# Reordering the rounds of the second cross-attention: output product first, transposes after the values

## What was changed

Nothing is computed differently; only order, waits and one PSUM region move.

- TensorE: the output product is first in the round, before the scores; the transposes of xn and xo come after the values and sums.
- The output product's PSUM region moves from bank 5 to bank 6, so two waits on the residual add before bank 5 is written again fall away, and the transposes wait for the residual add in their place.
- VectorE: the residual add stands before the statistics of the rows, the product o_t before the subtraction of the maximum.
- ScalarE: the two instructions for the reciprocal deviations go from the middle of the round to its end.

```diff
--- before.py
+++ after.py
@@ -669,7 +669,7 @@
         STEPS_2 = range(NT + LOGITS_2)
         NC = len(GCHUNKS)
         seen, seen_twice = NT, 2 * NT
-        q_ps, out_ps, o_ps, sums_ps = ps[:, 6, 2 * P:3 * P], ps[:, 5, P:2 * P], ps[:, 7, 0:P], ps[:, 7, P:2 * P]
+        q_ps, out_ps, o_ps, sums_ps = ps[:, 6, 2 * P:3 * P], ps[:, 6, 3 * P:4 * P], ps[:, 7, 0:P], ps[:, 7, P:2 * P]
         logit_2_ps = ps[:, 5, 0:E]
         scores_ps = ps[:, 0:GROUPS, 0:GK].rearrange("p g (h k) -> p g h k", k=NKEY)
         turn_banks = (4, 5, 4)
@@ -702,20 +702,21 @@
                     dve.wait_ge((s.y0, s.y1, s.y2, s.y3)[i_rows // TPB], 16)
                     nc.vector.scalar_tensor_tensor(base[:, i_rows, :], base[:, i_rows, :], coef[:, 0, i_rows:i_rows + 1],
                                                    res[:, i_rows, :], ALU.mult, ALU.add).then_inc(s.base, 1)
+                if i_out is not None:
+                    dve.wait_ge(s.pv, seen + i_out + 1)
+                    nc.vector.tensor_tensor(res[:, i_out, :], out_ps, base[:, i_out, :], ALU.add).then_inc(s.res, 1)
                 if i_rows is not None:
                     dve.wait_ge(s.base, i_rows + 1)
                     nc.vector.bn_stats(stats[:, i_rows % 2, :], base[:, i_rows, :]).then_inc(s.st_a, 1)
                 if i_out is not None:
-                    dve.wait_ge(s.pv, seen + i_out + 1)
-                    nc.vector.tensor_tensor(res[:, i_out, :], out_ps, base[:, i_out, :], ALU.add).then_inc(s.res, 1)
+                    dve.wait_ge(s.res, seen + i_out + 1)
+                    nc.vector.bn_stats(stats[:, 2 + i_out % 2, :], res[:, i_out, :]).then_inc(s.st_b, 1)
                 if i_rows is not None:
                     dve.wait_ge(s.st_a, seen + i_rows + 1)
                     if i_rows >= 4:
                         dve.wait_ge(s.xn, seen + i_rows - 3)
                     nc.vector.bn_aggr(mv[:, i_rows % 4, :], stats[:, i_rows % 2, :]).then_inc(s.mv_a, 1)
                 if i_out is not None:
-                    dve.wait_ge(s.res, seen + i_out + 1)
-                    nc.vector.bn_stats(stats[:, 2 + i_out % 2, :], res[:, i_out, :]).then_inc(s.st_b, 1)
                     dve.wait_ge(s.st_b, seen + i_out + 1)
                     if i_out >= 4:
                         dve.wait_ge(s.xo, seen + i_out - 3)
@@ -725,16 +726,17 @@
                     dve.wait_ge(s.scores, seen_twice + i + 1)
                     nc.vector.tensor_reduce(mx[:, :].rearrange("p (g h) -> p g h", g=GROUPS), scores_ps, AX.X,
                                             ALU.max).then_inc(s.max, 1)
+                i_values, = tiles(t, VALUES_2)
+                if i_values is not None:
+                    dve.wait_ge(s.rec, seen + i_values + 1)
+                    nc.vector.tensor_tensor(o_t[:, :], o_ps, sums_r[:, 1, :], ALU.mult).then_inc(s.o_t, 1)
+                if i is not None:
                     dve.wait_ge(s.max, seen + i + 1)
                     if i >= 1:
                         dve.wait_ge(s.exp, seen + i)
                     nc.vector.tensor_tensor(by_head(sub), scores_ps,
                                             spread(mx[:, :].rearrange("p (g h) -> p g h", g=GROUPS),
                                                    [P, GROUPS, GH, NKEY], 3), ALU.subtract).then_inc(s.sub, 1)
-                i_values, = tiles(t, VALUES_2)
-                if i_values is not None:
-                    dve.wait_ge(s.rec, seen + i_values + 1)
-                    nc.vector.tensor_tensor(o_t[:, :], o_ps, sums_r[:, 1, :], ALU.mult).then_inc(s.o_t, 1)
 
         def act_second_attention(act):
             s, L = att, LAYERS[1]
@@ -757,18 +759,6 @@
                     if i_router >= 2:
                         act.wait_ge(s.logit, seen + i_router - 1)
                     nc.scalar.copy(xo_t[:, i_router % 2, :], xo_ps).then_inc(s.xo_t, 1)
-                i_a, i_b = tiles(t, RSTD_A_2, RSTD_B_2)
-                slot = (t - 1) % 4
-                if i_a is not None or i_b is not None:
-                    if i_a is not None:
-                        act.wait_ge(s.mv_a, seen + i_a + 1)
-                    if i_b is not None:
-                        act.wait_ge(s.mv_b, seen + i_b + 1)
-
-                    both = slice(slot if i_a is not None else 4 + slot, 5 + slot if i_b is not None else 1 + slot, 4)
-                    nc.scalar.activation(rs[:, both, 0:1], mv[:, both, 1:2], ACT.Ln, bias=kc("eps")).then_inc(s.ln_a, 1)
-                    act.wait_ge(s.ln_a, seen + t)
-                    nc.scalar.activation(rs[:, both, 1:2], rs[:, both, 0:1], ACT.Exp, scale=-0.5).then_inc(s.rs_a, 1)
                 i, = tiles(t, VALUES_2)
                 if i is not None:
                     act.wait_ge(s.o, i + 1)
@@ -788,6 +778,18 @@
                     if c == 1 and i_query is not None:
                         act.wait_ge(s.q, i_query + 1)
                         nc.scalar.copy(q_t[:, i_query % 2, :], q_ps).then_inc(s.q_t, 1)
+                i_a, i_b = tiles(t, RSTD_A_2, RSTD_B_2)
+                slot = (t - 1) % 4
+                if i_a is not None or i_b is not None:
+                    if i_a is not None:
+                        act.wait_ge(s.mv_a, seen + i_a + 1)
+                    if i_b is not None:
+                        act.wait_ge(s.mv_b, seen + i_b + 1)
+
+                    both = slice(slot if i_a is not None else 4 + slot, 5 + slot if i_b is not None else 1 + slot, 4)
+                    nc.scalar.activation(rs[:, both, 0:1], mv[:, both, 1:2], ACT.Ln, bias=kc("eps")).then_inc(s.ln_a, 1)
+                    act.wait_ge(s.ln_a, seen + t)
+                    nc.scalar.activation(rs[:, both, 1:2], rs[:, both, 0:1], ACT.Exp, scale=-0.5).then_inc(s.rs_a, 1)
 
         def pool_second_attention(pool):
             s = att
@@ -817,17 +819,11 @@
                 last.then_inc(s.turned, 1)
 
             for t in STEPS_2:
-                i, i_router = tiles(t, QUERY_2, ROUTER_2)
-                if (i is not None or i_router is not None) and t > QUERY_2:
+                i, = tiles(t, OUT_2)
+                if i is not None:
+                    pe.wait_ge(s.o_t, i + 1)
                     pe.wait_ge(s.q_t, min(t - QUERY_2, NT))
-                if i is not None:
-                    pe.wait_ge(s.xn, seen + i + 1)
-                    nc.tensor.transpose(xn_ps, xn[:, i % 2, :], ident).then_inc(s.xn_turned, 1)
-                if i_router is not None:
-                    pe.wait_ge(s.xo, seen + i_router + 1)
-                    if i_router >= 1:
-                        pe.wait_ge(s.xo_t, seen + i_router)
-                    nc.tensor.transpose(xo_ps, xo[:, i_router % RING, :], ident).then_inc(s.xo_turned, 1)
+                    nc.tensor.matmul(out_ps, o_t[:, :], wqkvo1_sb[:, 3, :], start=True, stop=True).then_inc(s.pv, 1)
                 i, = tiles(t, SCORES_2)
                 if i is not None:
                     pe.wait_ge(s.q_t, i + 1)
@@ -841,14 +837,6 @@
                         last = nc.tensor.matmul(ps[:, g, 0:GK], q_t[rows_of[g], i % 2, :],
                                                 key_blk[rows_of[g], i // TPB, :], start=False, stop=True)
                     last.then_inc(s.scores, 1)
-                i, i_turned, i_logits = tiles(t, OUT_2, VALUES_2, LOGITS_2)
-                if i is not None:
-                    pe.wait_ge(s.o_t, i + 1)
-                    if i_logits is not None:
-                        pe.wait_ge(s.logit_out, seen + i_logits + 1)
-                    if i_turned is not None:
-                        pe.wait_ge(s.probs_t, seen_twice + i_turned * NC + 2)
-                    nc.tensor.matmul(out_ps, o_t[:, :], wqkvo1_sb[:, 3, :], start=True, stop=True).then_inc(s.pv, 1)
                 i, = tiles(t, VALUES_2)
                 if i is not None:
                     pe.wait_ge(s.probs_t, seen_twice + (i + 1) * NC)
@@ -866,7 +854,21 @@
                                                     stop=(c == NC - 1))
                     last.then_inc(s.o, 1)
                 i, i_router = tiles(t, QUERY_2, ROUTER_2)
-                i_turn, i_logits, i_out = tiles(t, SOFTMAX_2, LOGITS_2, OUT_2)
+                i_out, = tiles(t, OUT_2)
+                if i is not None or i_router is not None:
+                    if i_out is not None:
+                        pe.wait_ge(s.res, seen + i_out + 1)
+                    elif t > QUERY_2:
+                        pe.wait_ge(s.q_t, min(t - QUERY_2, NT))
+                if i is not None:
+                    pe.wait_ge(s.xn, seen + i + 1)
+                    nc.tensor.transpose(xn_ps, xn[:, i % 2, :], ident).then_inc(s.xn_turned, 1)
+                if i_router is not None:
+                    pe.wait_ge(s.xo, seen + i_router + 1)
+                    if i_router >= 1:
+                        pe.wait_ge(s.xo_t, seen + i_router)
+                    nc.tensor.transpose(xo_ps, xo[:, i_router % RING, :], ident).then_inc(s.xo_turned, 1)
```

(3 more changed lines are left out.)

## The program it belongs to

```python
x = x + jnp.tanh(g_ffn[0]) * _L0_ffn_ref(_layernorm(x), ...)
# second attention
q = einsum('bsd,hde->bhse', _layernorm(x), Wq)
k, v = ...                                   # from the context, 77 keys
scores = einsum('bhqe,bhke->bhqk', q, k) / sqrt(8)
scores = where(mask, -1e6, scores)
attn = softmax(scores, axis=-1)
out = einsum('bhqk,bhke->bhqe', attn, v)
x = x + jnp.tanh(g_xattn[1]) * (out.reshape(b, s, 128) @ Wo)
# then the router of the second mixture of experts
logits = _layernorm(x) @ Wr + br
```

## Where the time went without the edit

| what | value |
|---|---|
| median of the runs | 426.6 us |
| the profiled execution | 427.11 us |
| its span in the profile | 425.3 us |
| second attention in the trace | about 190 to 283 us |
| one full round (q_t copy at 237.94, next at 243.15) | 5.21 us |
| busy share over the whole span: PE, DVE, ACT, POOL | 78%, 62%, 47%, 49% |
| DVE L726, maximum over the keys, mean | 1412 ns |
| DVE L731, subtraction of the maximum, mean | 1442 ns |
| DVE L737, o_t, mean | 281 ns |
| ACT L749, exponential of the scores, mean | 1228 ns |
| ACT L779, reciprocal of the sums, mean | 310 ns |

### One profiled run, no edit

One profiled execution on the slowest core, in us unless ns is written; L12 is line 12 of the kernel. 1 busy time (PEld: TensorE's weight loads), 2 busy tenths in 40 slices (PEclk: granted clock), 3 DMA queues, 4 the chain that ended last, 5 costly groups with the idle time before them and its releaser, 6 DMA issues.

```text
span 425.3 us, 9272 instructions
## 1 busy us (share of the span) xinstructions
PE 331.6 (78%) x3034; PEld 278.1 (65%) x3035; DVE 262.5 (62%) x695; ACT 199.2 (47%) x538; POOL 208.8 (49%) x218
## 2 busy tenths in 40 slices
PE   1986999975699999638999999933599888888600
PEld 1564888853599999516677777721499777777500
DVE  2428999967455555248888877558466555554434
ACT  3455777746223233226888878726044323332121
POOL 1254687670757775431222221002567777777712
PEclk9988999996699999956999999965589999999955
DMA  6793000010111111087000000000011111111162
GB/s 207 288 372 91 7 20 20 27 32 1 43 38 45 49 43 39 32 285 210 7 16 14 15 15 15 15 19 1 25 49 54 49 49 56 49 49 49 52 195 109
DMA packets 19350, 29.27 MB, mean 69 GB/s; under 512 B 4349, under 2 KB 11313, under 8 KB 19185
## 3 DMA queue, kind: packets, MB, share of 16 engines
q1 hardware_dynamic: 14625, 19.60, 14.1%
q0 software_dynamic: 3968, 8.13, 6.0%
q10 hardware_dynamic: 720, 1.05, 0.7%
HBM read 21.56 MB, written 7.21 MB: 68 GB/s over the span
## 4 chain that ended last, share of the span: by engine, by line
PE 48%; POOL 21%; issue 12%; DVE 8%; DMA 5%; ACT 4%; SPq 0%; DVEq 0%; ACTq 0%; POOLq 0%
PE ps L1144 13%; POOL y_scratch L1094 7%; PE ps L1154 6%; PE ps L815 6%; POOL xg L1087 6%; POOL work L568 3%; PE ps L859 3%; PE ps L864 2%; POOL xn L579 2%; PE ps L841 2%; POOL xo L563 2%; PE ps L1067 2%; PE ps L851 2%; PE ps L333 2%; DMA y_scratch<-y_out,ids_put 1%
## 5 line engine op out<-in xcount | busy, mean ns | idle before, releaser
L1144 PE MATMUL ps<-xg_t,score_mat 128*128 128x128 f32 x680 | 91.8, 286 | 0.7 <-ACT xg_t L1169 0.3
L1144 PEld LDWEIGHTS ps<-xg_t,score_mat 128*128 128x128 f32 x680 | 84.5, 199 | 2.3 <-issue 0.9
L1094 POOL DMA_INDIRECT y_scratch<-y_out,ids_put x62 | 64.3, 1037 | 30.6 <-DVE y_out L1223 16.9
L1087 POOL DMA_INDIRECT xg<-xn_scratch,ids_get x62 | 61.1, 986 | 28.8 <-issue 17.1
L1154 PE MATMUL ps<-w_down,work 128*128 x496 | 65.3, 276 | 0.1
L1154 PEld LDWEIGHTS ps<-w_down,work 128*128 128x128 f32 x496 | 60.4, 192 | 0.3 <-issue 0.3
L1169 ACT COPY xg_t<-ps 128x128 f32<-128x128 f32 x62 | 16.5, 266 | 79.3 <-PE ps L1134 79.3
L1200 DVE COPY score_mat<-shared 128x512 f32 (+1 forms) x62 | 33.2, 538 | 18.0 <-issue 10.4
L1215 DVE TENSOR_TENSOR work<-ps,b_up 128x512 f32<-128x512 f32 x39 | 26.9, 689 | 25.5 <-PE ps L1144 25.4
L800 POOL TENSOR_SCALAR xn<-base,mv,rs 128x128 f32<-128x128 f32 x16 | 12.9, 809 | 53.6 <-ACT rs L771 53.6
L1134 PE MATMUL ps<-k_sb,xg 128*128 128x128 f32 x62 | 19.4, 313 | 18.4 <-DMA xg<-xn_scratch,ids_get 17.7
(11 more groups left out here) (194 smaller groups left out, 643.2 us busy)
## 6 DMA issues: line engine op xcount, KB each, us to landing
shared<-in_w SPq DMA_DIRECT2D x1, 4096.0 KB, 18.5
xn_scratch<-xo SPq DMA_DIRECT2D x32, 64.0 KB, 1.6
shared<-in_w SPq DMA_DIRECT2D x1, 2048.0 KB, 10.3
base<-y_scratch SPq DMA_DIRECT2D x6, 256.0 KB, 3.9
res<-in_x SPq DMA_DIRECT2D x1, 1024.0 KB, 7.2
xg<-xn_scratch,ids_get POOLq DMA_INDIRECT x62, 2.5
y_scratch<-y_out,ids_put POOLq DMA_INDIRECT x62, 2.3
wkv_sb<-in_wkv SPq DMA_DIRECT2D x1, 512.0 KB, 4.3
```

Source lines behind the costliest of these rows:

```text
L1087: pool.indirect_dma_start(xg[:, t % RING, :], None, xn_dram, bass.IndirectOffsetOnAxis(ap=ids_get[:, t:t + 1].bitcast(U32), axis=0)).then_ ...
L1094: pool.indirect_dma_start(y_dram, bass.IndirectOffsetOnAxis(ap=ids_put[:, j:j + 1].bitcast(U32), axis=0), y_out[:, j % RING, :], None).the ...
L1144: last = nc.tensor.matmul(bank[:, c % 4 * P:(c % 4 + 1) * P], w_slot[:, q, c * P:(c + 1) * P], xg_t[:, q, :], start=True, stop=True)
```

## A guess before measuring

The prediction took a TensorE-ScalarE loop to bound the second attention's 5.21 us rounds. A net 0.20 us more over some 13 rounds (+2.7 us) and +0.8 us in the last rounds gave 430.1 us, range 426.0 to 433.5.

## On the chip

The kernel now needs 0.7% more time.

The changed kernel takes 428.75 us (median of 9 runs, 427.29 to 430.39), the kernel before beside it 426.05 us (9 runs, 424.47 to 427.33). The ratio is 1.007, with a 95% interval of 1.0045 to 1.0096. The predicted time was 430.1 us.

The account below looks back on a forecast made before the run.

Parts of the forecast that it names:

- The loop through the late copies: TensorE-ScalarE loop, second attention: transposes leaving the front save 0.35 us; sums read 0.20 plus 0.35 us later; net +0.20 us per round.
- The loop through o_t and the subtraction: VectorE, second attention: o_t ahead makes the subtraction (1.44 us) wait for the reciprocal, and next scores for it; 5.45 us.
- The output product in front: TensorE, second attention: coming first, it removes VectorE's 0.70 us wait before the residual add, which does not close the loop.
- The count of rounds: Second attention: some 13 full rounds, at a net 0.20 us more each, give +2.7 us.
- The last rounds: End of second attention: late reciprocal deviations hold up VectorE's own normalizations, an estimated +0.8 us.
- The strongest way to the other side: Second attention: output-product wait limits, late transposes hide; up to 0.3 us less per round, 422.7 us; faster over 0.3%: 0.20.

## Looking back

### Why the prediction was right in its outcome and how its account fell short

**Slower, and by how much.** It forecast 430.1 us in a range of 426.0 to 433.5, and the kernel takes 428.75 us. The rise was forecast as 3.5 us and is 2.7 us.

**The main cause.** TensorE turns xn and xo behind the sums' products instead of ahead of the scores. ScalarE, in its own order, copies both before it reads the sums, so the read comes 1.57 us after the sums' products began instead of 0.90 us, and the reciprocal, the copies of the probabilities and the query copy follow it. When ScalarE was made to read the sums first, with the transposes still late, the round of 5.46 us fell to 5.02 and the kernel to 422.97 us. With the transposes put back ahead and all else new but the output product's bank and the wait that it needs, it took 421.03 us and 4.91 us a round. The Trainium skill, "TensorE: Matmul & The Clock Gate", section "Architectural detail: the array is 16× 32×32, not 1× 128×128", says that ScalarE and VectorE take their instructions strictly in order; the trace agrees: at 0.90 us after their products' start, as in the kernel before, the sums could have been read at 242.73, and ScalarE sits idle for the first copy until 243.08, makes both copies and reads the sums at 243.40.

**The loop through the late copies: mechanism right, size off.** The prediction had the transposes' departure from the front as a saving of 0.35 us, a first copy 0.20 us later than the sums' read had been and 0.35 us more for the two copies; net 0.20 us. The read moved by 0.67 us (0.90 to 1.57), not 0.55: the first copy comes 0.35 us later than the read would have, and the copies add 0.32 us. The saving was smaller than forecast: from the query copy to the sums' products it is 2.51 us with the transposes put back and 2.31 us with them late and the subtraction out of the way, 0.20 us for 0.35. Between the kernel with the transposes put back (4.91 us) and the changed one with the subtraction put ahead of o_t (5.36 us) the loop through the query copy differs by 0.45 us. That is what the late transposes cost there, and the term was less than half as large as it had to be.

**The loop through o_t and the subtraction: right.** The prediction had the subtraction wait for the reciprocal and made that loop 5.45 us. The round is 5.46 us, and the scores start 0.14 us after the subtraction's end. With o_t put back behind the subtraction the round is 5.36 us and the kernel takes 426.52 us. This loop closes the round only while the transposes are late: with them put back, VectorE has the same new order and the round is 4.91 us. And the forecast did not follow its own figure: 5.45 less 5.21 is 0.24 us a round, and it counted 0.20.

**The output product in front: the step that failed.** The prediction said that it removes VectorE's wait of 0.70 us, that this wait does not close the loop, and gave it nothing. Alone, with the bank and the waits that go with it, it makes the kernel 4.1 us faster (421.53 us for 425.6 beside it) and takes the round with router from 5.21 to 4.91 us. In these rounds the gain is on TensorE: a stop of 0.17 us ahead of the scores goes, and one of 0.31 us ahead of the logits becomes 0.20. VectorE's loop was close behind in them, at an estimated 5.03 us: from the output product's load at 244.84 to the subtraction's end at 249.00, then 0.11 us to the scores and 0.76 us from them to the next load. So without a shorter VectorE loop TensorE's savings could have brought about 0.18 us at most. In the rounds without router VectorE did close the loop. There, in the kernel before, the scores start 0.11 us after the subtraction's end (206.41 + 1.44 = 207.85, to 207.96):

```profile
206.41 1.44 DVE L731 TENSOR_TENSOR work<-ps,mx 128x1232 f32<-128x1232 f32 x1
...
207.96 0.13 PEld L838 LDWEIGHTS ps<-drop,kb_sb 1*128 1x128 bf16 x4 [0.29 <-issue]
...
209.29 0.29 DVE L710 TENSOR_TENSOR res<-ps,base 128x128 f32<-128x128 f32 x1 [0.66 <-PE ps L851]
```

That loop runs from the output product through the residual add, the statistics, maximum and subtraction to the scores and back. It is what the 5.08 us of these rounds were. With the output product first they took 4.70 us. VectorE's work, 4.51 us of 5.21 us by the prediction's subtraction of the one wait and 4.23 us by the profile's busy time from 225 to 265 us (32.51 of 40 us), said that VectorE was not full, and it was taken to say that no loop ran through it, which does not follow.

**Two errors that cancelled.** In a round with router the balance is −0.30 us for the output product in front, +0.45 us for the late transposes, +0.10 us for o_t ahead of the subtraction: +0.25 us. The prediction had 0 for the first and +0.20 in all. So the round came out near the forecast in part by luck. The parts do not simply add: put into the kernel before, the late transposes cost 0.36 us (5.21 to 5.57), and the output product in front with VectorE's earlier residual add then takes off 0.21 us (5.57 to 5.36).

**The count of rounds: nearly right.** It took 13 rounds at 0.20 us, which is 2.6 us and stands in the forecast as 2.7. In the traces the steady rounds with router differ by 0.25 us (six; the seventh by 0.16), those without by 0.10 us (two), the two at which the router's tiles set in by 0.39 us each, and the first rounds, in which the pipeline fills, by −0.2 us together. The sixteen query copies span 2.46 us more.

**The last rounds: too large, and the cause not shown.** The estimate was +0.8 us for VectorE's own normalizations, which wait for the reciprocal deviations at the end of ScalarE's round. The trace has +0.50 us, and this wait, which was not there before:

```profile
277.79 0.35 DVE L686 TENSOR_SCALAR xo<-res,mv,rs 128x128 f32<-128x128 f32 x1 [1.96 <-ACT rs L792]
```

But the wait does not set the length by itself. With o_t put back behind the subtraction it is still 1.97 us, and the last rounds take 18.50 us, less than the 18.77 of the kernel before; with only VectorE's and ScalarE's new orders it is 2.02 us and they take 20.09. TensorE's granted clock is not the same in this stretch either: in its last 6 to 7 us it is 0.80 before and 0.72 after the change. How much of the 0.50 us is the wait and how much the clock stays open.

**The strongest way to the other side.** It gave 422.7 us, at 0.3 us less a round, if the wait for the output product was the limit and the late transposes hid behind the turns of the probabilities. Its first half held in the rounds without a router tile; in those with one TensorE's and ScalarE's loop was the limit, and the 0.30 us came from TensorE. Its second half did not hold: the late transposes did not hide. With both transposes and output product in front the time was 421.03 us.

### What to carry to other kernels

Before an instruction moves later on one engine, look at what waits for it on the next engine and what stands behind that wait in order: two copies of 0.27 us that had run in a gap held up a read whose data were ready. Close every loop of a pipelined round by adding its rows, also the loops through an engine with idle time; in this kernel one loop closed the rounds with a router tile and another those without. When a change has several parts, price each part alone, because here a part worth 4 us was buried under others that together cost more.

### What was not expected of the hardware

- TensorE's weight loads stop for 0.42 us behind the scores' products, which use 32 rows each, in both orders: ahead of the output product in the kernel before, ahead of the values in the changed one. The Trainium skill, "TensorE: Matmul & The Clock Gate", section "The mechanism", says that a weight load is pulled ahead of running products where its group of rows does not conflict with theirs, or into the background weight buffer. The trace agrees in that the scores' own loads follow one another without a stop, and that in the kernel before the full-height load for the turn of xo starts while the product that turns xn runs (243.73, 0.31 us). Why the load behind the scores stops was not taken apart.

```profile
243.77 0.14 PEld L830 LDWEIGHTS ps<-k_sb,xo 128*128 128x128 f32 x1
```

- One wait fewer ahead of the logits goes with 0.11 us less idle time there (0.31 to 0.20 us), though what it waited for had long been done. The three kernels that keep the wait have 0.31 us in their steady rounds, the five without it 0.20, with the transposes early or late. In all eight the output product's place changes together with the wait, so that the wait is the cause is not shown.
- TensorE's granted clock falls inside the last rounds, and not at the same place in each kernel. With the transposes put back ahead it is 1.00 in the first 8 us behind the last query copy, 0.89 in the next 5 and 0.50, the lower of its two levels (1.2 and 2.4 GHz), in the rest; in the kernel before it is 1.00, 1.00 and 0.80. The fall follows 1.20 us in which TensorE ran no product, and the values' products, 0.86 us in the rounds, take 1.20 us:

```profile
273.46 1.20 PE L859 MATMUL ps<-probs_t,value_blk 128*32 128x128 f32 x24 [1.20 <-DVE res L707]
```
